# One core's gated transformer stack: gathering half of an expert layer's rows in one run, ahead of the next layer's first row shifts

## The chip, the cores and the metric

The kernel runs on one core of one Trainium2 chip. The metric is the device time of one execution in microseconds. The engines are TensorE (PE, whose weight loads show as PEld), VectorE (DVE), ScalarE (ACT), GpSimd (POOL) and SyncE (SP, which only starts transfers here).

## What is computed

Four layers over x of 16 batches by 256 rows by 128 features, float32. Each layer adds a gated cross-attention (16 heads of 8 features, 64 context rows per batch) and a gated feed-forward part, each on a layer-normed x. The reference, cut to the order of the parts:

```python
x = x + tanh(g_xattn[0]) * L0_xattn(layernorm(x), ctx)   # softmax over the heads
x = x + tanh(g_ffn[0])   * L0_ffn(layernorm(x))          # 8 experts, the 2 best per row, and a shared one
x = x + tanh(g_xattn[1]) * L1_xattn(layernorm(x), ctx)   # bias, mask, softmax over the keys
x = x + tanh(g_ffn[1])   * L1_ffn(layernorm(x))          # one ternary 128x128 matrix
...
x = x + tanh(g_ffn[3])   * L3_ffn(layernorm(x))          # 8 experts, the best one per row
```

The change sits between the second and the third of these lines. In `L0_ffn` a row's result is the sum of the outputs of its two experts, each times a weight, added to x.

## The kernel before

The 4096 rows of x stay in SBUF as 32 tiles of 128 rows. Four tiles make a chunk, so there are eight chunks; a batch is two tiles, so a chunk is two batches.

**Layer 0's experts.** Rows are sorted by expert: POOL scatters them to `sorted_x` in DRAM, SP loads groups of 512 sorted rows, PE, ACT and DVE run the expert on them, and SP stores the outputs to `sorted_y`. This is done for the first half of the rows (chunks 0 to 3), then for the second (chunks 4 to 7). When a half's stores have landed, POOL gathers each row's two expert outputs back into `xrows` with indirect DMAs, each of which brings one expert choice of one tile (128 rows by 128 features). A chunk has 4 tiles and 2 choices, so 8 gathers; a half has 32. `fetch` (line 1117) issues a chunk's gathers or a part of them, `fetch_half` (line 1129) first waits for the stores of the half. `combine` (line 1031) on DVE waits for a chunk's 8 gathers, adds them with 8 weighted sums (line 1042) to x and takes the statistics of the 4 tiles (line 369) for the layer norm. The first half's gathers and sums run beside the experts of the second half.

**The stream.** Layers 1 to 3 up to the last attention are one program of steps, written out by hand for each engine (`stream_tensor`, `stream_scalar`, `stream_vector`, `stream_gpsimd`; no scheduler moves anything). Step n runs from -4 to 49; batches are numbered through the layers, 16 to a layer. In step n

- PE turns the probabilities of batch n (line 1369), weighs values (line 1384), normalises a chunk's rows into columns (`norm_rows`, line 1338) and, at the end of the step, makes the scores of batch n + 2 (line 1358);
- DVE adds the bias to the two tiles of scores of batch n + 1 (`add_bias`, line 1577), takes the row maxima (`row_max`, line 1585), scales the outputs of batch n - 1 (lines 1590, 1594), adds the attention of batch n - 2 to x (`add_attention`, line 1602), and last, in the steps that `combine_at` names, runs a `combine` of the second half;
- POOL, in even steps, works out a chunk's means and inverse deviations (`spread`, lines 1673 to 1685), then subtracts the row maxima from the two tiles (`shift`, line 1664), with an addition of a bias row to x between them in odd steps (`add_row`, line 1691), and last, in the steps that `fetch_at` names, issues gathers of the second half;
- ACT exponentiates (line 1496), evacuates banks, and normalises the rows that `spread` prepared (`normalise`, line 1526).

PE can't run `norm_rows` of a chunk before ACT's `normalise`, and that not before POOL's `spread`. Each engine does its list in order. The shift of step n is what PE's line 1369 of step n + 1 waits for; PE's scores at the end of step n are what `add_bias` of step n + 1 waits for.

Of the second half's 32 gathers, the 8 of chunk 4 are issued in step -4, the first one, in which nothing is shifted yet; the other 24 come three at a time at the ends of steps -1 to 6. The sums of chunks 4, 5, 6 and 7 stand at the ends of DVE's steps 2, 4, 6 and 8. The layer norm of these chunks is prepared on POOL in steps 4, 6, 8 and 10.

Of the kernel before, what the change touches and what calls it, by code (L numbers as in the profile page):

```python
# [26 lines left out]
NC = NT // CH  # L27
# [66 lines left out]
def build(nc, ins, out, sorted_x, sorted_y):  # L94
    ctx = ExitStack()
    with ctx:
# [1020 lines left out]
        def fetch(pool, r, c, part):  # L1117

            nch = CHOICES[r]
            nt, s, k = CH * nch, c % 2, c // 2  # L1120
            if k and part[0] == 0:
                pool.wait_ge(s_ga[r][s], k * nt * 16)
            if r == 0 and c >= NC // 2 and part[0] == 0:
                pool.wait_ge(*FF[0].x(NC + c - NC // 2 + 1))
            at = c * nt % NT
            for m in part:
                nc.gpsimd.indirect_dma_start(fetched[:, at + m, :], None, sorted_y[c // (NC // 2)], bass.IndirectOffsetOnAxis(rows[:, c * nt + m:c * nt + m + 1], 0)).then_inc(s_ga[r][s], 16)  # L1127

        def fetch_half(pool, r, h, chunks):

            for s in range(2):
                pool.wait_ge(s_st[r][s], (h + 1) * GROUPS[r] // 4 * 16)
            for cc in chunks:
                fetch(pool, r, h * (NC // 2) + cc, range(CH * CHOICES[r]))
# [99 lines left out]
        def layer(n):  # L1234
            return 1 + n // B

        def query_norm(n):

            return (n + 4) // 2 if n % 2 == 0 and 0 <= (n + 4) // 2 < NB // 2 else None

        def ffn_norm(n):

            return (n - 4) // 2 if n % 2 == 0 and 0 <= (n - 4) // 2 < 2 * B // 2 else None
# [9 lines left out]

        def combine_at(n):

            return {2: 0, 4: 1, 6: 2, 8: 3}.get(n)

        def fetch_at(n):

            first = 3 * (n + 1)  # L1260
            return [(NC // 2 + 1 + k // 8, k % 8) for k in range(max(first, 0), min(first + 3, 24))] if n >= -1 else []

        def ternary_at(n):

# [33 lines left out]
        def inverted(n):  # L1298

            chunks = sorted(c % NC for c in (query_norm(n), ffn_norm(n)) if c is not None)  # L1300
            return slice(chunks[0], chunks[-1] + 1, max(chunks[-1] - chunks[0], 1)), len(chunks)
# [266 lines left out]
        def stream_vector(dve):  # L1568
# [66 lines left out]
            for n in range(FIRST, FINAL):  # L1635
                if 0 <= 2 * (n + AHEAD) - 2 < NU:
                    add_bias(2 * (n + AHEAD) - 2)
                    add_bias(2 * (n + AHEAD) - 1)
                    row_max(2 * (n + AHEAD) - 2)
                if 0 <= 2 * (n + AHEAD) - 1 < NU:  # L1640
                    row_max(2 * (n + AHEAD) - 1)
                if 0 <= n - 1 < NB:
                    scale_outputs(n - 1)
                if ternary_at(n) is not None:
                    add_ternary(ternary_at(n))
                if down_at(n) is not None:
                    add_four(down_at(n))
                if 0 <= n - 2 < NB:
                    add_attention(n - 2)
                if combine_at(n) is not None:  # L1650
                    combine(dve, 0, 1, combine_at(n))

        def stream_gpsimd(pool):

            steps = [0]

            def step(op):
                steps[0] += 1
                op.then_inc(s_lnp, 1)

            def shift(u):
                pool.wait_ge(s_max, u + 1)
                rows_ = ring[:, u % NS, :].rearrange("p (h k) -> p h k", k=SK)
                nc.gpsimd.tensor_tensor(rows_, rows_, mx[:, u % 4, 0:NH].rearrange("p h -> p h ()").broadcast_to([P, NH, SK]), ALU.subtract).then_inc(s_shift, 1)  # L1664

            def spread(n, use):

                if normed[use]:
                    pool.wait_ge(s_xn, normed[use])
                chunks, k = inverted(n)  # L1670
                rows_ = st[:].rearrange("p (c t) s -> p c t s", c=NC)[:, chunks]
                a2, dd = lna[:, 0:k], lnd[:, 0:k]
                step(nc.gpsimd.tensor_tensor(a2, rows_[:, :, :, 1:3], rows_[:, :, :, 4:6], ALU.add))
                step(nc.gpsimd.tensor_tensor(dd, rows_[:, :, :, 1], rows_[:, :, :, 4], ALU.subtract))
                pool.wait_ge(s_lnp, steps[0])
                step(nc.gpsimd.tensor_tensor(a2, a2, lnc[:].rearrange("p c -> p () () c").broadcast_to([P, k, CH, 2]), ALU.mult))
                step(nc.gpsimd.tensor_tensor(dd, dd, dd, ALU.mult))
                pool.wait_ge(s_lnp, steps[0])
                step(nc.gpsimd.tensor_scalar(dd, dd, 0.25, EPS, ALU.mult, ALU.add))
                pool.wait_ge(s_lnp, steps[0])  # L1680
                step(nc.gpsimd.tensor_tensor(dd, dd, a2[:, :, :, 1], ALU.add))
                pool.wait_ge(s_lnp, steps[0])
                step(nc.gpsimd.tensor_tensor(lnr[:, 0:k], dd, lnh[:, 0:k], ALU.pow))
                pool.wait_ge(s_lnp, steps[0])
                nc.gpsimd.tensor_tensor(lnb[:, 0:k], a2[:, :, :, 0], lnr[:, 0:k], ALU.mult).then_inc(s_rstd, 1)  # L1685

            def add_row(use, row, done):
                c = use[1]
                pool.wait_ge(s_xn, normed[use] + 1)
                xt = x[:, c % NC * CH:c % NC * CH + CH, :]  # L1690
                nc.gpsimd.tensor_tensor(xt, xt, row.rearrange("p d -> p () d").broadcast_to([P, CH, D]), ALU.add).then_inc(done, 1)

            pool.wait_ge(s_four, FOUR_SET)
            for n in range(FIRST, FINAL):
                cq, cf = query_norm(n), ffn_norm(n)
                lastq, lastf = query_norm(n - 1), ffn_norm(n - 2)
                if cq is not None:
                    pool.wait_ge(*((s_bn1, CH * (cq + 1)) if cq < NC else (s_bnq, CH * (cq - NC + 1))))
                if cf is not None:
                    pool.wait_ge(s_bnf, CH * (cf + 1))  # L1700
                if cq is not None or cf is not None:
                    spread(n, ("query", cq) if cq is not None else ("ffn", cf))
                if 0 <= 2 * (n + AHEAD) - 2 < NU:
                    shift(2 * (n + AHEAD) - 2)
                if lastf is not None and lastf >= B // 2:
                    add_row(("ffn", lastf), b2c[:], s_b2)
                if lastq is not None:
                    add_row(("query", lastq), bx[:, layer(2 * lastq) - 1, :], s_bx)
                if 0 <= 2 * (n + AHEAD) - 1 < NU:
                    shift(2 * (n + AHEAD) - 1)  # L1710
                if n == FIRST:
                    fetch_half(pool, 0, 1, range(1))
                for c, m in fetch_at(n):
                    fetch(pool, 0, c, range(m, m + 1))

        @block.tensor
        def _(pe):
# [58 lines left out]
        @block.gpsimd  # L1776
        def _(pool):
            pool.wait_ge(ld["ctx"], 16)
            pool.wait_ge(ld["const"], 9 * 16)
            pool.wait_ge(ld["attw"], 9 * 16)  # L1780
            pool.wait_ge(s_vz, 1)
            att_gpsimd(pool, 0)
            moe_gpsimd(pool, 0)
            stream_gpsimd(pool)
            moe_gpsimd(pool, 1)
# [61 lines left out]
```

## Time and profile before

| | |
|---|---|
| median of 3 runs | 1285.45 us (1282.76 to 1285.62) |
| the profiled execution, its own time | 1282.91 us |
| its span, first to last instruction | 1281.1 us |
| granted TensorE clock, mean of the span | 0.908 of full speed |
| busy: PE, DVE, ACT, POOL | 80%, 62%, 49%, 48% |

The busy shares are means over a program with very different stages: the profiled execution has layer 0 up to about 554 us, then the stream up to about 1050 us, then the experts of layer 3. The change touches only the stretch from about 557 to 670 us, so its worth is read from the rows of that stretch. In a timeline, a row's number in brackets is the idle time of the engine ahead of it, with what ended it; rows of one line that follow each other are merged (x8), and the us are then from the first's start to the last's end.

### The profile page before, as it was taken

The page shows a single profiled execution, that of the slowest core. Times are in us where ns is not written, and L with a number is a line of the kernel's source. Part 1 is how long each engine was busy: PE and PEld are TensorE (multiplying, and loading weights), DVE is VectorE, ACT ScalarE, POOL GpSimd, SP SyncE. Part 2 cuts the span into 40 slices and gives each one's busy share as a digit, 9 for nine tenths or more (in the row PEclk, how much of TensorE's full clock was granted, in tenths as well). Part 3 has the DMA queues.
Part 4 walks back from the last instruction along what each step waited for, and adds up shares of the span by engine and source line. Part 5 has one row for each costly group of instructions (what it writes and reads, how often), then busy time and mean ns, then how long its engine had stood idle before and what let it go on. Part 6 is the DMA issues. An engine that isn't in the chain of part 4 may idle for free.

```text
span 1281.1 us, 26151 instructions
## 1 busy us (share of the span) xinstructions
PE 1028.0 (80%) x9004; PEld 830.6 (65%) x9004; DVE 790.0 (62%) x1698; ACT 632.4 (49%) x1448; POOL 610.2 (48%) x652
## 2 busy tenths in 40 slices
PE   0599999645997999948789899999999985319980
PEld 0477677543777999935567676777777764309980
DVE  2899999535007567827899877455564883415651
ACT  1544444331224666647567776565655553206650
POOL 0244544304777007258867777445454561074314
PEclk9799999856998999989899999999999996559995
DMA  8910000000111224210000000000400000022323
GB/s 243 288 44 1 1 1 2 1 0 27 62 46 52 70 68 117 70 34 21 22 9 2 1 2 2 2 1 2 149 2 1 2 2 1 1 66 75 86 70 99
DMA packets 75428, 55.81 MB, mean 44 GB/s; under 512 B 7363, under 2 KB 68419, under 8 KB 75204
## 3 DMA queue, kind: packets, MB, share of 16 engines
q1 hardware_dynamic: 69188, 41.92, 11.4%
q0 software_dynamic: 6144, 12.60, 3.3%
q8 instruction: 61, 1.00, 0.3%
q14 instruction: 35, 0.29, 0.1%
HBM read 32.48 MB, written 22.02 MB: 43 GB/s over the span
## 4 chain that ended last, share of the span: by engine, by line
PE 64%; DVE 15%; issue 7%; ACT 5%; POOL 5%; SPq 1%; DMA 1%; DVEq 1%; ACTq 0%; POOLq 0%
PE psS L969 8%; PE psO L975 8%; PE psT L1369 5%; PE psO L1433 4%; PE psS L1425 4%; PE psO L1384 3%; PE psS L1358 3%; PE psO L898 3%; PE psS L890 2%; PE psM L464 2%; DVE rden L682 2%; POOL xrows L1127 2%; DVE x L1042 2%; PE psO L1391 2%; DVE ring L670 2%
## 5 line engine op out<-in xcount | busy, mean ns | idle before, releaser
L1664 POOL TENSOR_TENSOR ring<-ring,mx 128x1024 f32<-128x1024 f32 x96 | 182.2, 1905 | 131.7 <-DVE mx L1585 131.3
L1496 ACT ACTIVATE pT<-psT 128x512 f32<-128x512 f32 x192 | 114.5, 596 | 148.4 <-PE psT L1369 148.1
L1020 ACT ACTIVATE pT<-psS,b1copy 128x128 f32<-128x128 f32 x512 | 145.9, 368 | 84.6 <-PE psS L969 84.5
L1127 POOL DMA_INDIRECT xrows<-sorted_y,rows x96 | 93.1, 970 | 188.0 <-DMA sorted_y<-pT 135.5
L969 PE MATMUL psS<-ring 128*128 128x128 f32 x1024 | 138.6, 279 | 10.5 <-DVE ring L1060 9.7
L1577 DVE TENSOR_TENSOR ring<-psS,bias 128x1024 f32<-128x1024 f32 x96 | 112.9, 1218 | 46.2 <-PE psS L1358 45.7
L975 PE MATMUL psO<-ring,pT 128*128 128x128 f32 x1024 | 137.2, 278 | 0.7 <-ACT pT L1020 0.7
L1369 PE MATMUL psT<-ident,ring 128*128 128x128 f32 x768 | 122.4, 282 | 17.8 <-ACT pT L1496 10.9
L969 PEld LDWEIGHTS psS<-ring 128*128 128x128 f32 x1024 | 126.9, 195 | 12.5 <-DVE ring L1060 6.8
L744 POOL TENSOR_TENSOR ring<-ring,rden 128x1024 f32<-128x1024 f32 x32 | 75.3, 2354 | 114.6 <-DVE rden L684 114.6
L975 PEld LDWEIGHTS psO<-ring,pT 128*128 128x128 f32 x1024 | 126.4, 194 | 1.3 <-ACT pT L1020 1.3
L1369 PEld LDWEIGHTS psT<-ident,ring 128*128 128x128 f32 x768 | 85.4, 142 | 60.8 <-issue 36.9
L1057 DVE COPY ring<-w 128x512 f32 x128 | 60.4, 472 | 88.5 <-PE psO L975 66.8
L1585 DVE TENSOR_REDUCE mx<-ring 128x16 f32<-128x1024 f32 x96 | 112.0, 1208 | 0.0
L1160 POOL DMA_INDIRECT sorted_x<-late,ix x96 | 93.4, 973 | 37.0 <-issue 24.1
L632 ACT ACTIVATE pT<-psT 128x512 f32<-128x512 f32 x64 | 38.2, 597 | 75.5 <-PE psT L548 75.5
L1526 ACT ACTIVATE xn<-x,lnb,lnr 128x128 f32<-128x128 f32 x160 | 65.8, 493 | 11.8 <-POOL lnb L1685 11.8
L1624 DVE TENSOR_TENSOR x<-psO,x 128x512 f32<-128x512 f32 x16 | 11.1, 691 | 85.5 <-PE psO L1433 85.5
L682 DVE TENSOR_REDUCE rden<-ring 128x64 f32<-128x1024 f32 x32 | 61.4, 1918 | 0.0
L1433 PE MATMUL psO<-w,xrows 128*128 128x128 f32 x512 | 59.9, 275 | 0.3 <-ACT vblk L1518 0.3
L1433 PEld LDWEIGHTS psO<-w,xrows 128*128 128x128 f32 x512 | 58.4, 192 | 0.5 <-issue 0.5
L1425 PE MATMUL psS<-w 128*128 128x512 f32 x128 | 57.6, 592 | 0.0
(230 smaller groups left out, 2096.9 us busy)
## 6 DMA issues: line engine op xcount, KB each, us to landing
w<-w_dram SPq DMA_DIRECT2D x34, 256.0 KB, 6.0
ring<-sorted_x SPq DMA_DIRECT2D x32, 256.0 KB, 3.1
sorted_y<-pT SPq DMA_DIRECT2D x32, 256.0 KB, 2.3
sorted_x<-late SPq DMA_DIRECT2D x20, 256.0 KB, 3.7
out_dram<-x SPq DMA_DIRECT2D x1, 2048.0 KB, 8.7
sorted_x<-late,ix POOLq DMA_INDIRECT x96, 2.2
xrows<-sorted_y,rows POOLq DMA_INDIRECT x96, 2.5
ctxz<-ctxz_dram SPq DMA_DIRECT2D x1, 1056.0 KB, 11.9
```

Of the source, the lines that this page charges most:

```text
L969: mm = nc.tensor.matmul(psS[:, t % 2, f * P:(f + 1) * P], wcopy[:, t, 0, f, :], xgT[:, s, t * P:(t + 1) * P], start=True, stop=True)
L975: mm = nc.tensor.matmul(psO[:, s, t * P:(t + 1) * P], hs[:, t % 2, f, :], wcopy[:, t, 1, f, :], start=(f == 0), stop=(f == nf - 1))
L1020: op = nc.scalar.activation(hs[:, t % 2, f, :], psS[:, t % 2, f * P:(f + 1) * P], func, bias=b1copy[:, t, f:f + 1])
L1127: nc.gpsimd.indirect_dma_start(fetched[:, at + m, :], None, sorted_y[c // (NC // 2)], bass.IndirectOffsetOnAxis(rows[:, c * nt + m:c * nt ...
L1160: nc.gpsimd.indirect_dma_start(sorted_x[h], bass.IndirectOffsetOnAxis(ix[:, s, m:m + 1], 0), xstage[:, s, m // nch, :], None).then_inc(s_s ...
L1369: mm = nc.tensor.transpose(psT[:, i * P:(i + 1) * P], ring[:, u % NS, p * P:(p + 1) * P], ident[:])
L1425: nc.tensor.matmul(psS[:, k, :], w21[:, e, f * P:(f + 1) * P], xf[c % 2], start=True, stop=True).then_inc(s_up, 1)
L1433: mm = nc.tensor.matmul(psB[:, t * P:(t + 1) * P], fourT[:, i % 2, k, t * P:(t + 1) * P], w22[:, e, f, :], start=(k == 0), stop=(k == 3))
L1496: nc.scalar.activation(pT[:, u % 2, 4 * h:4 * h + 4, :].rearrange("p a q -> p (a q)"), psT[:, :], ACT.Exp).then_inc(s_pT, 1)
L1577: nc.vector.tensor_tensor(ring[:, u % NS, :].rearrange("p (g h k) -> p g h k", g=NG, h=GH), psS[:, :, qt * 256:(qt + 1) * 256].rearrange(" ...
L1585: nc.vector.tensor_reduce(mx[:, u % 4, 0:NH], ring[:, u % NS, :].rearrange("p (h k) -> p h k", k=SK), AXX, ALU.max).then_inc(s_max, 1)
L1664: nc.gpsimd.tensor_tensor(rows_, rows_, mx[:, u % 4, 0:NH].rearrange("p h -> p h ()").broadcast_to([P, NH, SK]), ALU.subtract).then_inc(s_ ...
```

## The change

Two places change. `combine_at` names steps 0, 1, 2, 3 in place of 2, 4, 6, 8. `fetch_at` goes, and `fetch_half` at the end of POOL's step -4 gathers all four chunks of the second half and not just the first. Nothing else moves; the number of instructions stays the same.

```diff
         def combine_at(n):
-            return {2: 0, 4: 1, 6: 2, 8: 3}.get(n)
-
-        def fetch_at(n):
-
-            first = 3 * (n + 1)
-            return [(NC // 2 + 1 + k // 8, k % 8) for k in range(max(first, 0), min(first + 3, 24))] if n >= -1 else []
+            return {0: 0, 1: 1, 2: 2, 3: 3}.get(n)
...
                 if n == FIRST:
-                    fetch_half(pool, 0, 1, range(1))
-                for c, m in fetch_at(n):
-                    fetch(pool, 0, c, range(m, m + 1))
+                    fetch_half(pool, 0, 1, range(NC // 2))
```

After the change the file is shorter, so a line below the first place has a number that is 5 lower (`shift` is line 1659), below the second 7 lower.

POOL before, from the end of step -4 (L1127 are gathers, L1691 is `add_row` of step -3, L1673 the first instruction of step -2's `spread`):

```order
L1685 TENSOR_TENSOR lnb<-lna,lnr 128x4 [waits norm_steps]
L1127 DMA xrows<-sorted_y,rows 128x128 [waits fetch0_0,ffn0_x,sorted_store0_1,sorted_store0_0]
L1127 DMA xrows<-sorted_y,rows 128x128 x7
L1691 TENSOR_TENSOR x<-x,bx 128x512 [waits normed]
L1673 TENSOR_TENSOR lna<-st 128x8 [waits normed,stats_after_experts]
```

POOL at the same place with the change (L1680, L1686 and L1668 are the former L1685, L1691 and L1673):

```order
L1680 TENSOR_TENSOR lnb<-lna,lnr 128x4 [waits norm_steps]
L1127 DMA xrows<-sorted_y,rows 128x128 [waits fetch0_0,ffn0_x,sorted_store0_1,sorted_store0_0]
L1127 DMA xrows<-sorted_y,rows 128x128 x7
L1127 DMA xrows<-sorted_y,rows 128x128 [waits ffn0_x,fetch0_1]
L1127 DMA xrows<-sorted_y,rows 128x128 x7
L1127 DMA xrows<-sorted_y,rows 128x128 [waits ffn0_x,fetch0_0]
L1127 DMA xrows<-sorted_y,rows 128x128 x7
L1127 DMA xrows<-sorted_y,rows 128x128 [waits ffn0_x,fetch0_1]
L1127 DMA xrows<-sorted_y,rows 128x128 x7
L1686 TENSOR_TENSOR x<-x,bx 128x512 [waits normed]
L1668 TENSOR_TENSOR lna<-st 128x8 [waits normed,stats_after_experts]
```

The 24 gathers of chunks 5 to 7 now stand ahead of `add_row` and of step -2's `spread`, and ahead of every shift of the stream; the groups of three at the ends of steps -1 to 6 are gone.

DVE before, steps 0 and 1 and the beginning of step 2:

```order
L1577 TENSOR_TENSOR ring<-psS,bias 128x1024 x2
L1585 TENSOR_REDUCE mx<-ring 128x16 x2
L1577 TENSOR_TENSOR ring<-psS,bias 128x1024 x2
L1585 TENSOR_REDUCE mx<-ring 128x16 x2
L1590 RECIPROCAL rc<-psO 128x32
L1594 TENSOR_TENSOR vraw<-psO,rc 128x256
L1577 TENSOR_TENSOR ring<-psS,bias 128x1024 x2
```

DVE in the same steps with the change (line numbers 5 lower, L1042 and L369 as before):

```order
L1572 TENSOR_TENSOR ring<-psS,bias 128x1024 x2
L1580 TENSOR_REDUCE mx<-ring 128x16 x2
L1042 SCALAR_TENSOR_TENSOR x<-xrows,pw,x 128x128 x8
L369 BN_STATS st<-x 128x6 x4
L1572 TENSOR_TENSOR ring<-psS,bias 128x1024 x2
L1580 TENSOR_REDUCE mx<-ring 128x16 x2
L1585 RECIPROCAL rc<-psO 128x32
L1589 TENSOR_TENSOR vraw<-psO,rc 128x256
L1042 SCALAR_TENSOR_TENSOR x<-xrows,pw,x 128x128 x8
L369 BN_STATS st<-x 128x6 x4
L1572 TENSOR_TENSOR ring<-psS,bias 128x1024 x2
```

A chunk's sums and statistics now stand at the end of each of steps 0 to 3, ahead of the next step's `add_bias`; the ends of steps 4, 6 and 8 have none any more.

## Rows read from the trace of the kernel before

**Rows 1.** The page: span, and busy time of each engine (us, share of the span, instructions).

```profile
span 1281.1 us, 26151 instructions
...
PE 1028.0 (80%) x9004; PEld 830.6 (65%) x9004; DVE 790.0 (62%) x1698; ACT 632.4 (49%) x1448; POOL 610.2 (48%) x652
```

**Rows 2.** Chain of waits from 545 to 680 us: start us, us, what.

```profile
554.12 2.30 DMA sorted_y<-pT
...
566.07 0.94 POOL xrows L1127
567.04 1.27 POOL x L1691
569.70 1.06 POOL lnr L1683
```

**Rows 3.** Timelines of ACT, then PE: start us, us, instruction, idle time before and its releaser.

```profile
571.06 1.65 ACT L1526 ACTIVATE xn<-x,lnb,lnr 128x128 f32<-128x128 f32 x4 [11.25 <-POOL lnb L1685]
572.76 1.12 PE L1338 MATMUL psO<-ident,xn 128*128 128x128 f32 x4 [11.12 <-ACT xn L1526]
```

**Rows 4.** POOL groups, 478 to 518 us: count, busy us, mean ns, idle us before.

```profile
L1127 POOL DMA_INDIRECT xrows<-sorted_y,rows x32 | 30.8, 962 | 76.3 <-DMA sorted_y<-pT 66.8 <-issue 9.4
```

**Rows 5.** Timeline of POOL: first gather, shift of step -1, shifts of step 0.

```profile
557.19 1.08 POOL L1127 DMA_INDIRECT xrows<-sorted_y,rows  x1 [35.34 <-DMA sorted_y<-pT]
...
570.98 1.90 POOL L1664 TENSOR_TENSOR ring<-ring,mx 128x1024 f32<-128x1024 f32 x1
...
582.44 3.76 POOL L1664 TENSOR_TENSOR ring<-ring,mx 128x1024 f32<-128x1024 f32 x2
```

**Rows 6.** Timeline of DVE, steps 0 to 13 of the stream.

```profile
578.73 2.36 DVE L1577 TENSOR_TENSOR ring<-psS,bias 128x1024 f32<-128x1024 f32 x2 [12.97 <-PE psS L1358]
...
594.17 2.36 DVE L1577 TENSOR_TENSOR ring<-psS,bias 128x1024 f32<-128x1024 f32 x2 [3.58 <-PE psS L1358]
...
600.45 5.46 DVE L1042 SCALAR_TENSOR_TENSOR x<-xrows,pw,x 128x128 f32<-128x128 f32 x8
605.95 0.87 DVE L369 BATCH_NORM_STATS2 st<-x 128x6 f32<-128x128 f32 x4
606.73 2.34 DVE L1577 TENSOR_TENSOR ring<-psS,bias 128x1024 f32<-128x1024 f32 x2
...
611.24 0.35 DVE L1590 RECIPROCAL rc<-psO 128x32 f32<-128x32 f32 x1
...
611.96 0.48 DVE L1602 SCALAR_TENSOR_TENSOR x<-psM,tg,x 128x256 f32<-128x256 f32 x1
...
614.93 2.35 DVE L1577 TENSOR_TENSOR ring<-psS,bias 128x1024 f32<-128x1024 f32 x2 [1.97 <-PE psS L1358]
...
628.12 2.33 DVE L1577 TENSOR_TENSOR ring<-psS,bias 128x1024 f32<-128x1024 f32 x2
...
636.75 2.36 DVE L1577 TENSOR_TENSOR ring<-psS,bias 128x1024 f32<-128x1024 f32 x2 [2.40 <-PE psS L1358]
...
665.89 2.30 DVE L1042 SCALAR_TENSOR_TENSOR x<-xrows,pw,x 128x128 f32<-128x128 f32 x8
...
669.01 2.34 DVE L1577 TENSOR_TENSOR ring<-psS,bias 128x1024 f32<-128x1024 f32 x2
...
699.68 2.35 DVE L1577 TENSOR_TENSOR ring<-psS,bias 128x1024 f32<-128x1024 f32 x2 [0.68 <-PE psS L1358]
```

**Rows 7.** Timeline of POOL beside steps 2 and 3.

```profile
601.35 3.89 POOL L1664 TENSOR_TENSOR ring<-ring,mx 128x1024 f32<-128x1024 f32 x2
...
610.28 1.90 POOL L1664 TENSOR_TENSOR ring<-ring,mx 128x1024 f32<-128x1024 f32 x1 [1.17 <-DVE mx L1585]
...
613.37 1.90 POOL L1664 TENSOR_TENSOR ring<-ring,mx 128x1024 f32<-128x1024 f32 x1
```

**Rows 8.** Windows: us, busy us of PE, PEld, DVE, ACT, POOL, granted clock, DMA share, GB/s.

```profile
565.00:570.00 5.00, 0.00 (x0) 0.00 (x0) 0.75 (x1) 0.00 (x0) 4.34 (x10) 0.50 0.15 39
...
610.00:620.00 10.00, 7.81 (x72) 5.22 (x73) 7.93 (x13) 3.18 (x8) 8.77 (x11) 0.83 0.08 20
```

## The prediction

> **What bounds the kernel now.** I looked first at the page [rows 1]. No engine is busy for the whole span, so the shares tell little about one stretch: POOL is busy 48% on the average and still sets the pace where the change is made. I then followed the chain of waits through that stretch [rows 2]. It leaves the experts with SP's last store of the second half (554.12 us), then runs through POOL alone: gathers up to 566.07 + 0.94, the bias row at 567.04, the inverse deviation of step -2's `spread` at 569.70. Only then do ACT and PE go on, and their timelines say how long they stood [rows 3]: ACT was idle for 11.25 us because of POOL's `lnb`, PE for 11.12 us because of ACT. So at the start of the stream everything waits for POOL's list, in order, and what is put ahead in that list is paid in full.
>
> The price of a gather on POOL comes from the first half, where 32 stand in one run [rows 4]: 30.8 us busy and 9.4 us between them, (30.8 + 9.4) / 32 = 1.256 us each. The last part of the view is POOL's own timeline [rows 5]: first gather of the second half at 557.19 us, step -1's shift at 570.98, step 0's shifts at 582.44.
>
> Further on the bound changes. DVE's timeline shows where a step begins, by its `add_bias` [rows 6]. Steps 0 to 8, from 578.73 to 669.01 us, take 90.28 us. A step without sums or gathers takes (699.68 - 669.01) / 4 = 7.67 us (steps 9 to 12). Step 3, with gathers and no sums, takes 8.20 (606.73 to 614.93), step 5 takes 8.63 (628.12 to 636.75). Step 2, with sums, takes 12.56 (594.17 to 606.73), and step 4 takes 13.19 (614.93 to 628.12). So in this stretch a step is long where DVE has the sums, much more than where POOL has gathers.
>
> **The change part by part.** Against the profiled execution's own 1282.91 us.
>
> *The 24 gathers put in front.* They stand on POOL behind chunk 4's eight and ahead of the first `add_row`, of step -2's `spread` and of all shifts. 24 x 1.256 = **+30.1 us**, all of it on the path, since nothing covers it: ACT and PE are the engines that wait [rows 3], DVE stands for PE's scores already (12.97 us ahead of 578.73) [rows 6]. Scores, biases and maxima of step -1 are done before and stay where they are; step -1's shift moves from 570.98 to about 601.1 us, step 0's `add_bias` from 578.73 to about 608.9. The semaphores in the run cost nothing: chunk 6 waits for chunk 4's landing, and eight gathers of chunk 5 (10 us) stand between; the same pattern ran in the first half at the price above.
>
> *The gathers taken out of steps -1 to 6, and the sums moved.* These go together, because they decide the length of steps 0 to 8. POOL loses 24 x 1.256 us of work, but what a step gives back is only what DVE and PE don't need anyway.
>
> Steps 0 to 3 now each have a combine. DVE's work ahead of it is 4.51 us in step 0 (two biases, two maxima, 606.73 to 611.24 in step 3's rows), 5.23 in step 1 (outputs are scaled too, up to 611.96) and 6.28 in steps 2 and 3 (attention added too, 594.17 to 600.45) [rows 6]. Behind that come the 8 sums and the statistics, whose price has two known ends: 3.12 us in step 8, where no shift runs beside them (665.89 to 669.01), and 6.28 in step 2 (600.45 to 606.73), where POOL's two shifts do, 601.35 to 605.24 [rows 6, 7]. A sum, 0.29 us by itself (2.30 / 8), evidently stands still while POOL subtracts: all sums of step 2 were over 0.67 us after the shifts. So for four steps: 22.3 + 4 x 3.12 = 34.8 us at the least, 22.3 + 4 x 6.28 = 47.4 at the most.
>
> Which of the two depends on when the shifts run. With no gathers ahead of them they follow DVE's maximum at once, 3.55 us behind the step's beginning (606.73 to 610.28 in step 3); in an even step both are over at 3.55 + 3.76 = 7.31, in an odd one, with the bias row between them, at 8.54 (613.37 + 1.90 - 606.73) [rows 5 to 7]. Letting one sum slip in wherever one POOL instruction ends, and adding 0.8 us of statistics: step 0 starts its sums at 4.51, one slips in at 5.43, seven run from 7.31: 10.15 us. Step 1 starts at 5.23, two slip in, six run from 8.54: 11.1. Step 2 starts at 6.28, eight run from 7.31: 10.4. Step 3 starts at 6.28, one slips in, seven run from 8.54: 11.4. Together 43.1 us, which I take.
>
> Steps 4 to 8 have neither sums nor gathers. Steps 9 to 12 would make them 5 x 7.67 = 38.4, step 5 5 x 8.63 = 43.2. I take the mean of steps 3 and 5, 8.4, nearest in place and content (keys and values of the next layer are made there too, and each follows a step that ran late): 42.1 us.
>
> So steps 0 to 8 take 43.1 + 42.1 = 85.2 against 90.28: **-5.1 us**. The bounds are 34.8 + 38.4 = 73.2 (-17.1) and 47.4 + 43.2 = 90.6 (+0.3).
>
> *What costs nothing.* The earlier sums let the layer norms of chunks 4 to 7 be prepared no sooner, since these stand in steps 4 to 10 of POOL's list. The first combine waits for nothing: it begins about 613 us, and the gathers are issued by 597.
>
> **Sum:** 1282.91 + 30.1 - 5.1 = 1307.9, bounds 1282.91 + 13.0 = 1295.9 and 1282.91 + 30.4 = 1313.3. The median of the runs shown is 2.54 us above the profiled execution; on that footing the forecast is **1310.5 us**. Later stages follow from the stream's chain and give nothing back. By more than 0.3% (3.9 us) either way the measurement can tell it from no change.
>
> A rule weighed. In the run of 32, a gather occupies POOL for 1.256 us [rows 4]. The Trainium skill, page "DMA: Bandwidth & Descriptors", section "Anatomy of one DMA — SWDGE (gpsimd) path", puts the roughly 2 us of such a transfer mostly into the completion receipt, and says of descriptor generation that one "can emit a lot of descriptors before the incremental cost shows up". By its 50 ns of dispatch the run would cost some 1 us more and the sum would be an estimated 1279. The trace does not agree: the cost shows up with every gather.
>
> **The rivals.**
>
> *Burst for nothing (faster).* If gathers put in one run overlapped on POOL, the start would move by next to nothing and the 5.1 us of the steps would be won: 1277.8, on the median 1280.3. It is faster by over 3.9 us only where a further gather holds POOL for less than (5.1 - 3.9) / 24 = 0.05 us. Against it stand all 32 gathers of the first half at 1.256 us [rows 4]. I give it 1%. This is the case that the page's sentence above would make.
>
> *POOL is the bound throughout (faster).* For it: POOL is busy 4.34 of 5 us from 565 us and 8.77 of 10 from 610 [rows 8]. Then the order of its list would not matter, the steps would give back the 30.1 us, and three combines, no longer beside late shifts, (those of steps 2, 4 and 6, priced as step 2) would win 3 x (6.28 - 3.12) = 9.5 us: 1273.4, on the median 1276. It decides where steps 0 to 8 fall under 60 us, 6.7 each. Against it: DVE alone needs 34.8 us in steps 0 to 3 even with free sums, and steps 9 to 12, where POOL has no gathers, still take 7.67. Half of such a return would leave about no change: 4% for each of the two.
>
> *PE at the lower clock (slower still).* PE would stand idle for some 41 us (11.1 + 30.1). Its granted clock was 0.50 between 565 and 570, where it had nothing to do, so half of full speed (1.2 GHz of 2.4), and 0.83 between 610 and 620, with PE busy 7.81 of the 10 us [rows 8]. That dip lost 0.17 x 10 = 1.7 us of full speed. Steps 0 to 3 would now all be bound by DVE and leave PE idle in each; if each has such a dip and it lies on the path, that is 4 x 1.7 = +6.8 us: 1317.3. For it: the dip came in just such a stretch, behind a step with sums. Against: there DVE was the later one, and much of a slower PE hides behind it. 13%.
>
> *The change doesn't do what it says:* the gathers can't be held back behind a semaphore, as worked out above; I give it nothing.
>
> **How the numbers follow.** Forecast 78%, lower clock 13%, POOL throughout 4%, no change 4%, free burst 1%. Faster by over 0.3%: 5%; within: 4%; slower: 91%. The range begins between the lower bound of the sum on its two footings (1295.9, and 1298.4 on the median) and reaches up to the clock's case: 1297 to 1318.
>
> **What would show it.** In the profile after: 32 gathers in a row from about 557 to 597 us; PE and ACT idle for 41 us, not 11; step 0's `add_bias` at about 609 us and step 9's at about 694 (669.01 + 25.1); the sums in steps 0 to 3 between 2.3 and 5.5 us. I'm wrong if step 9 begins before 685 us (then DVE's sums or the plain steps were cheaper than I took them) or after 701 (clock, or sums that hold up more than DVE), or if the run of gathers ends before 590.

## The result, and the profile after

The changed kernel takes 1307.88 us, median of 4 runs (1306.3 to 1309.23), against 1284.11 us (4 runs, 1280.36 to 1285.62) for the kernel before in the same comparison: ratio 1.0187, 95% interval 1.0167 to 1.0208. It is slower, by 23.8 us; the interval lies clear of 1. Its profiled execution took 1306.3 us, 23.4 us more than the profiled one of before (1282.91).

The page, as [rows 1]: the busy time of every engine is within 1.2 us of what it was. What changed is when the work is done.

```profile
span 1304.5 us, 26151 instructions
...
PE 1027.8 (79%) x9004; PEld 830.8 (64%) x9004; DVE 790.5 (61%) x1698; ACT 633.1 (49%) x1448; POOL 609.0 (47%) x652
```

The chain of waits from 550 to 630 us, as [rows 2] (start us, us, what; "issue" is time without a wait that the profile shows):

```profile
553.83 2.29 DMA sorted_y<-pT
...
594.49 0.94 POOL xrows L1127
595.43 0.30 issue
595.73 0.94 POOL xrows L1127
...
596.70 1.27 POOL x L1686
...
600.72 1.66 ACT xn L1521 x4
...
606.29 2.06 PE psS L1353 x16
608.38 2.36 DVE ring L1572 x2
610.74 2.25 DVE mx L1580 x2
612.99 3.45 DVE x L1042 x4
616.47 1.15 DVE x L1042 x4
```

Read from the top: the store lands, and then for 40 us the path is a string of gathers, each 0.94 us and 0.30 us of issue. From 600.72 it passes over ACT and PE, and at 608.38 it goes over to DVE. POOL's groups from 556 to 598 us (columns as in [rows 4]) count the run, and POOL's timeline (columns as in [rows 5]) shows what was behind it: the bias row, which stood at 567.04 before [rows 2], and the shift of step -1, at 570.98 before [rows 5].

```profile
L1127 POOL DMA_INDIRECT xrows<-sorted_y,rows x32 | 30.3, 948 | 44.8 <-DMA sorted_y<-pT 35.3 <-issue 9.4
```

```profile
556.89 1.08 POOL L1127 DMA_INDIRECT xrows<-sorted_y,rows  x1 [35.33 <-DMA sorted_y<-pT]
...
596.70 1.27 POOL L1686 TENSOR_TENSOR x<-x,bx 128x512 f32<-128x512 f32 x1
...
600.64 1.90 POOL L1659 TENSOR_TENSOR ring<-ring,mx 128x1024 f32<-128x1024 f32 x1
...
611.95 3.81 POOL L1659 TENSOR_TENSOR ring<-ring,mx 128x1024 f32<-128x1024 f32 x2 [3.63 <-DVE mx L1580]
```

Timelines of ACT, then PE, as [rows 3]: both stood for 41 us in place of 11.

```profile
600.72 1.65 ACT L1521 ACTIVATE xn<-x,lnb,lnr 128x128 f32<-128x128 f32 x4 [41.20 <-POOL lnb L1680]
602.42 1.11 PE L1333 MATMUL psO<-ident,xn 128*128 128x128 f32 x4 [41.08 <-ACT xn L1521]
```

DVE's timeline, as [rows 6] (L1572 is `add_bias` and begins a step; L1042 are a chunk's sums):

```profile
560.85 2.36 DVE L1572 TENSOR_TENSOR ring<-psS,bias 128x1024 f32<-128x1024 f32 x2 [6.50 <-PE psS L1353]
...
608.38 2.36 DVE L1572 TENSOR_TENSOR ring<-psS,bias 128x1024 f32<-128x1024 f32 x2 [42.92 <-PE psS L1353]
...
612.91 4.70 DVE L1042 SCALAR_TENSOR_TENSOR x<-xrows,pw,x 128x128 f32<-128x128 f32 x8
...
618.43 2.34 DVE L1572 TENSOR_TENSOR ring<-psS,bias 128x1024 f32<-128x1024 f32 x2
...
623.66 5.00 DVE L1042 SCALAR_TENSOR_TENSOR x<-xrows,pw,x 128x128 f32<-128x128 f32 x8
...
629.48 2.34 DVE L1572 TENSOR_TENSOR ring<-psS,bias 128x1024 f32<-128x1024 f32 x2
...
635.62 3.27 DVE L1042 SCALAR_TENSOR_TENSOR x<-xrows,pw,x 128x128 f32<-128x128 f32 x8
...
639.72 2.34 DVE L1572 TENSOR_TENSOR ring<-psS,bias 128x1024 f32<-128x1024 f32 x2
...
646.02 4.23 DVE L1042 SCALAR_TENSOR_TENSOR x<-xrows,pw,x 128x128 f32<-128x128 f32 x8
...
651.07 2.34 DVE L1572 TENSOR_TENSOR ring<-psS,bias 128x1024 f32<-128x1024 f32 x2
...
659.33 2.36 DVE L1572 TENSOR_TENSOR ring<-psS,bias 128x1024 f32<-128x1024 f32 x2 [2.03 <-PE psS L1353]
...
691.63 2.36 DVE L1572 TENSOR_TENSOR ring<-psS,bias 128x1024 f32<-128x1024 f32 x2 [0.67 <-PE psS L1353]
```

The difference can be cut into three pieces at the beginnings of steps -1, 0, 4 and 9, each the beginning of the step's `add_bias`. Those of before are in [rows 6], except step -1's:

```profile
561.14 2.35 DVE L1577 TENSOR_TENSOR ring<-psS,bias 128x1024 f32<-128x1024 f32 x2 [6.50 <-PE psS L1358]
```

Step -1 begins at 561.14 us before and 560.85 after, step 0 at 578.73 and 608.38, step 4 at 614.93 and 651.07, step 9 at 669.01 and 691.63:

| | before | after | difference |
|---|---|---|---|
| step -1 (the gathers in front lie in it) | 17.59 | 47.53 | +29.94 |
| steps 0 to 3 | 36.20 | 42.69 | +6.49 |
| steps 4 to 8 | 54.08 | 40.56 | -13.52 |

The last two together are 6.49 - 13.52 = -7.03 us, and +29.94 - 7.03 = +22.9 us is nearly the whole 23.4 us.

Windows of after (columns as in [rows 8]; the sum is over the ten windows of 10 us from 570 to 670):

```profile
580.00:590.00 10.00, 0.00 (x0) 0.00 (x0) 0.00 (x0) 0.00 (x0) 7.56 (x9) 0.50 0.21 53
...
610.00:620.00 10.00, 7.39 (x79) 4.93 (x80) 9.93 (x17) 8.16 (x16) 3.81 (x2) 1.00 0.00 0
...
630.00:640.00 10.00, 6.05 (x51) 4.05 (x54) 9.86 (x22) 5.41 (x11) 3.89 (x3) 0.66 0.01 2
...
sum 100.00, PE 53.16 PEld 38.13 DVE 56.92 ACT 43.96 POOL 65.10; mean PE 5.32 PEld 3.81 DVE 5.69 ACT 4.40 POOL 6.51
```

From 580 to 590 us POOL works alone. In the four windows from 610 to 650 us DVE is busy 9.83 to 9.93 of 10 us, and POOL 3.81 to 7.62. Before, POOL was busy 8.77 of 10 from 610 to 620 us [rows 8]. It had been nearly full in this stretch (82.56 of 100 us from 570 to 670, and the 0.3 us ahead of each gather on top) and is so no longer; DVE now has next to no idle time in steps 0 to 3, and POOL's freed time is left unused.

### The profile page after: what moved, and what is told of

Read it like the earlier page. It is cut to its first block, busy times and chain, and to the rows that moved or that the text cites. A ratio compares the mean times of both kernels' runs of the same rounds, so it can differ in the third digit from the quotient of the medians.

```text
span 1304.5 us, 26151 instructions
## 1 busy us (share of the span) xinstructions
PE 1027.8 (79%) x9004; PEld 830.8 (64%) x9004; DVE 790.5 (61%) x1698; ACT 633.1 (49%) x1448; POOL 609.0 (47%) x652
## 4 chain that ended last, share of the span: by engine, by line
PE 64%; DVE 14%; issue 7%; POOL 6%; ACT 5%; SPq 1%; DMA 1%; DVEq 1%; ACTq 0%; POOLq 0%
PE psS L969 8%; PE psO L975 8%; PE psT L1364 5%; PE psO L1428 4%; PE psS L1420 4%; PE psO L1379 3%; PE psS L1353 3%; POOL xrows L1127 3%; PE psO L898 3%; PE psS L890 2%; PE psM L464 2%; DVE rden L682 2%; PE psO L1386 2%; DVE ring L670 2%; PE psT L548 2%
## 5 line engine op out<-in xcount | busy, mean ns | idle before, releaser
L1127 POOL DMA_INDIRECT xrows<-sorted_y,rows x96 | 92.0, 958 | 189.5 <-DMA sorted_y<-pT 135.9
L1572 DVE TENSOR_TENSOR ring<-psS,bias 128x1024 f32<-128x1024 f32 x96 | 113.0, 1219 | 70.5 <-PE psS L1353 70.0
L969 PE MATMUL psS<-ring 128*128 128x128 f32 x1024 | 138.6, 279 | 10.9 <-DVE ring L1060 10.2
L1057 DVE COPY ring<-w 128x512 f32 x128 | 59.8, 467 | 86.9 <-PE psO L975 66.1
L1619 DVE TENSOR_TENSOR x<-psO,x 128x512 f32<-128x512 f32 x16 | 11.1, 692 | 85.5 <-PE psO L1428 85.5
L1060 DVE COPY ring<-w 128x512 f32 x128 | 59.7, 466 | 0.0
```

Source lines behind the costliest of these rows:

```text
L969: mm = nc.tensor.matmul(psS[:, t % 2, f * P:(f + 1) * P], wcopy[:, t, 0, f, :], xgT[:, s, t * P:(t + 1) * P], start=True, stop=True)
L1572: nc.vector.tensor_tensor(ring[:, u % NS, :].rearrange("p (g h k) -> p g h k", g=NG, h=GH), psS[:, :, qt * 256:(qt + 1) * 256].rearrange(" ...
```

## The experiments

Every time below is against the kernel before on the same chip (medians 1284.93, 1284.47 and 1283.49 us in the three studies); a ratio is estimated from the single runs and can differ by 0.1% from the quotient of the medians. My theory is the prediction's: a gather in front costs its 1.25 us in full, and steps 0 to 8 give back little, because DVE needs the time anyway. The rivals were that the price comes from the moved sums, or from PE's clock after the long gap, or that a gather is this dear only in the place in front. The opposite change, no gather in front at all, asks whether the same price can be won back. Line numbers differ by a few between the variants (`add_bias` is L1572 in the changed kernel, L1576 in most variants). In the diffs a `-` line is that of the changed kernel, or, from `none_in_front` on, that of the kernel before; lines that say the same in numbers (`combine_at`, `fetch_at`) are partly left out.

**burst_sums_back: the gathers in front alone, the sums where they were.**

```diff
-            return {0: 0, 1: 1, 2: 2, 3: 3}.get(n)
+            return {2: 0, 4: 1, 6: 2, 8: 3}.get(n)
```

> All 32 gathers in one run as in the changed kernel, but the sums back at the ends of steps 2, 4, 6 and 8. My theory: the run of gathers costs its 30 us at the start whatever the sums do, so step 0's add_bias comes at about 608 us; the four sums then stand in even steps only, where the two shifts are over at 7.3 us from the step's beginning, and take about 3.3 us each in place of 4.7, 5.0, 3.3 and 4.2: some 4 us less than the changed kernel, so +20 us against the kernel before (+18 to +22). Rival 1, the 7 us that the changed kernel gave back in steps 0 to 8 come from the sums having moved: +30. Rival 2, the place of the sums is worth nothing: +24.

Measured: 1306.79 us, ratio 1.0166 (1.0142 to 1.019), +21.9 us. Step -1 takes 47.52 us as after the whole change, steps 0 to 8 take 82.04 (83.25 with the sums moved). So the moved sums are no part of the price that shows: they make the steps 1.2 us longer, and I had expected 4. They are no part of the give-back either: that comes with the gathers being gone from between the shifts. POOL then subtracts as soon as DVE has a maximum, and the sums meet fewer shifts. They took 5.46, 5.46, 5.58 and 2.30 us before, 18.8 together, and 3.16, 4.02, 3.47 and 2.30 here, 12.95. That is 5.85 us less, beside the 8.24 us that the steps won. How much of the one makes up the other isn't shown: in the changed kernel the sums take 17.20 us, 4.25 more than here, and the steps are only 1.2 us longer.

**sixteen_in_front: half of the dose.** Sixteen gathers in front, the rest in steps 1 to 6, the sums in steps 2, 4, 6 and 8 as before.

```diff
-                    fetch_half(pool, 0, 1, range(NC // 2))
+                    fetch_half(pool, 0, 1, range(2))
+                for c, m in fetch_at(n):
+                    fetch(pool, 0, c, range(m, m + 1))
```

> Chunks 4 and 5 (16 gathers) in step -4, the other 16 at the steps where the kernel before has them (1 to 6), sums at 2, 4, 6 and 8. My theory: 8 gathers more ahead of the shifts are 8 x 1.25 = 10 us on the path, and steps -1 to 1, which lose them, give back little since DVE and PE set their length: step 0's add_bias at about 589 us and +8 us against the kernel before (+6 to +10). Rival, POOL's sum of work is the bound and its order is worth nothing: 0.

Measured: 1291.56 us, ratio 1.0045 (1.0028 to 1.0062), +6.6 us. Step -1 takes 27.55 us, 9.96 more than before: 8 more gathers, 1.245 us each. The price at the start is a straight line through 8, 16 and 32 gathers.

**burst_after_shifts: the same run of gathers in another place.** Eight in step -4, and 24 in one run behind the shifts of step -1; the sums in steps 0 to 3 as in the changed kernel.

```diff
-                    fetch_half(pool, 0, 1, range(NC // 2))
+                    fetch_half(pool, 0, 1, range(1))
+                for c, m in fetch_at(n):
+                    fetch(pool, 0, c, range(m, m + 1))
```

> 8 gathers in step -4 as before, the other 24 in one run at the end of POOL's step -1, behind step -2's spread and step -1's shifts; sums at 0, 1, 2, 3. My theory: the run is on the path wherever a shift is queued behind it, but here step -1's shifts, step 0's scores and the ramp of PE and ACT go ahead first: step 0's add_bias stays at about 579 us, the stall moves to step 0's shift (about 612 us in place of 582) and some 10 us of it are covered by work that could run: +16 us against the kernel before (+12 to +20). Rival 1, only the spread that stands behind the run makes it dear: +5 or less. Rival 2, it costs the same wherever it stands: +24.

Measured: 1298.31 us, ratio 1.0105 (1.0088 to 1.0122), +13.4 us. In DVE's timeline step 0 begins where it did before, but step 1, at 586.68, comes to a stop. PE's timeline, below it, says what for: step 0's shift.

```profile
579.00 2.35 DVE L1576 TENSOR_TENSOR ring<-psS,bias 128x1024 f32<-128x1024 f32 x2 [12.96 <-PE psS L1357]
...
615.81 0.36 DVE L1589 RECIPROCAL rc<-psO 128x32 f32<-128x32 f32 x1 [24.54 <-PE psO L1390]
```

```profile
610.89 1.12 PE L1368 MATMUL psT<-ident,ring 128*128 128x128 f32 x4 [25.63 <-POOL ring L1663]
```

The run goes from 576.40 to 606.19 us, and step 0's shifts begin at 608.93 (582.44 before [rows 5]). Steps 0 and 1 together take 41.59 us. The changed kernel, which has the same sums there and no gathers, takes 21.10, so the 24 gathers of 1.25 us, 30 together, cost about 20.5. The steps behind give part of it back, having no gathers any more. So a run of gathers is paid wherever a shift that others wait for stands behind it, but not everywhere at the same price: here step 0's work, and the sums, which meet fewer shifts (2.34 and 3.22 us in place of 4.70 and 5.00), cover about a third of it, as I had expected, and the whole costs +13.4 us and not +23.8. In front of the first `spread` no engine has such work left.

**burst_sums_in_gap: fill the gap with the sums.** All gathers in front as in the change, all four chunks' sums at the end of step -1, where DVE only waits.

```diff
-            return {0: 0, 1: 1, 2: 2, 3: 3}.get(n)
+            return {-1: (0, 1, 2, 3)}.get(n, ())
...
-                if combine_at(n) is not None:
-                    combine(dve, 0, 1, combine_at(n))
+                for cc in combine_at(n):
+                    combine(dve, 0, 1, cc)
```

> The run of 32 gathers, and all four sums at the end of DVE's step -1, where DVE stands idle for 43 us while POOL gathers. My theory: the sums run beside gathers and not beside shifts, so each chunk's 8 sums take 2.3 us; steps 0 to 3 lose them and fall from 42.7 us to about 30; +11 us against the kernel before (+9 to +14), with step 0's add_bias still at 608 us. Rival, steps 0 to 3 are bound by something else (PE, or the clock) and the sums are hidden there: +22 to +24.

Measured: 1297.84 us, ratio 1.0103 (1.0086 to 1.012), +12.9 us. Timeline of DVE in that kernel:

```profile
568.53 2.33 DVE L1042 SCALAR_TENSOR_TENSOR x<-xrows,pw,x 128x128 f32<-128x128 f32 x8 [2.77 <-DMA xrows<-sorted_y,rows]
...
598.69 2.31 DVE L1042 SCALAR_TENSOR_TENSOR x<-xrows,pw,x 128x128 f32<-128x128 f32 x8 [6.74 <-DMA xrows<-sorted_y,rows]
...
609.10 2.36 DVE L1576 TENSOR_TENSOR ring<-psS,bias 128x1024 f32<-128x1024 f32 x2 [7.19 <-PE psS L1357]
```

Beside gathers the 8 sums take 2.3 to 2.4 us each time, beside shifts 3.3 to 5.0 in the changed kernel. Step -1 takes 47.95 us (47.53 in the changed kernel), so the sums cost next to nothing there. Steps 0 to 3 take 31.74 us where the changed kernel needs 42.69. Those 10.9 us are the sums, and they are the difference between the two kernels' excesses over before (23.8 and 12.9). What is left, +12.9 us, is the 30 us of the gap less what steps 0 to 8 give back, which now take 71.85 us against 90.28 before.

**burst_clock_kept: does the price come from PE's clock?** 176 multiplications that nobody reads, on PE in the gap (each shows as two in the timeline).

```diff
+WARM = 176
...
             def norm_rows(use):
+                if use == ("query", 1):
+                    for _ in range(WARM):
+                        nc.tensor.matmul(psT[:, 0:P], ident[:], ident[:], start=True, stop=True)
```

> The changed kernel with 176 matmuls of the identity into a bank that is free then, on PE ahead of the second chunk's norm_rows, where PE waits 41 us for the run of gathers. My theory: the granted clock stays at full speed through the wait, and only norm_rows, values and scores of step -1, which ran at half speed, get shorter, by about 2.4 us on the path: step 0's add_bias at 606 in place of 608.4 us, and -2 us against the changed kernel, so about +21.5 us against the kernel before. Rival, the lower clock after the long wait is the larger part of the change's price: -7 us or more against the changed kernel (+17 or less).

Measured: 1304.74 us, ratio 1.0166 (1.0151 to 1.018), +20.3 us. That is 3.5 us less than after the change, with intervals that still overlap. Timeline of PE in that kernel, the filling and the scores behind it:

```profile
562.21 41.06 PE L1333 MATMUL psT<-ident 128*128 128x128 f32 x352
...
605.91 1.15 PE L1357 MATMUL psS<-xnT,qTs 32*128 32x256 f32 x16
```

The scores took 2.06 us in the chain of after, at a granted clock of 0.50 to 0.58 (600 to 610 us), half of full speed (1.2 GHz of 2.4); here they take 1.15 at 1.00. Step -1 takes 45.28 us, 2.25 less. Of the later steps two are longer than in the changed kernel (step 4: 8.63 against 8.26, step 5: 9.09 against 8.34), and the clock is 0.71 there from 650 to 660 us, where the changed kernel has 0.85. So the clock is worth 2.25 us at the start, of which 1.1 are left at step 9, and no large part of the price.

**none_in_front: no gather ahead of the shifts at all.** All 32 in steps -1 to 8, two to four a step, the sums in steps 3, 5, 7 and 9; POOL waits for the stores only at the end of step -2.

```diff
-            return {2: 0, 4: 1, 6: 2, 8: 3}.get(n)
+            return {3: 0, 5: 1, 7: 2, 9: 3}.get(n)
...
+            return [(NC // 2 + k // 8, k % 8) for k in {-1: (0, 1, 2, 3), 0: (4, 5, 6), 1: (7, 8, 9, 10), 2: (11, 12), 3: (13, 14, 15, 16), 4: (17, 18), 5: (19, 20, 21, 22), 6: (23, 24), 7: (25, 26, 27, 28), 8: (29, 30, 31)}.get(n, ())]
...
-                if n == FIRST:
-                    fetch_half(pool, 0, 1, range(1))
+                if n == -2:
+                    fetch_half(pool, 0, 1, range(0))
```

> The opposite of the change: no gather ahead of the shifts (POOL waits for the stores after step -2's spread), all 32 at the ends of steps -1 to 8 (4, 3, 4, 2, 4, 2, 4, 2, 4, 3), sums at 3, 5, 7 and 9. My theory, that each gather ahead of the first shift costs 1.25 us on the path: step 0's add_bias comes 10 us or more earlier than in the kernel before (about 566 to 569 us), and the 8 gathers and later sums take some of it back in steps 0 to 9: -2 to -5 us against the kernel before. Rival, POOL's sum of work is the bound of this stretch: 0 or slower.

Measured: 1282.42 us, ratio 0.9993 (0.9983 to 1.0003): no difference that shows, at the edge of what I had expected. Yet the start was won. Timeline of DVE, the beginnings of steps -1, 0 and 1:

```profile
563.15 2.35 DVE L1576 TENSOR_TENSOR ring<-psS,bias 128x1024 f32<-128x1024 f32 x2 [5.76 <-PE psS L1357]
567.68 2.34 DVE L1576 TENSOR_TENSOR ring<-psS,bias 128x1024 f32<-128x1024 f32 x2
578.14 2.35 DVE L1576 TENSOR_TENSOR ring<-psS,bias 128x1024 f32<-128x1024 f32 x2 [5.87 <-PE psS L1357]
```

Step -1 takes 4.53 us in place of 17.59, 13.06 less. By the beginning of step 14 (706.87 us, before 707.53) only 2.7 us of that are left: 143.72 us from step -1 to step 14 against 146.39. The sums of the windows from 570 to 670 us say why. First the kernel before, then this one:

```profile
sum 100.00, PE 77.60 PEld 57.23 DVE 77.43 ACT 63.49 POOL 82.56; mean PE 7.76 PEld 5.72 DVE 7.74 ACT 6.35 POOL 8.26
```

```profile
sum 100.00, PE 81.32 PEld 60.38 DVE 71.21 ACT 62.42 POOL 88.99; mean PE 8.13 PEld 6.04 DVE 7.12 ACT 6.24 POOL 8.90
```

POOL is busy 88.99 of 100 us, and the 0.3 us ahead of each gather come on top, so it is nearly full: it stands for another engine only once in steps 0 to 8, 0.52 us for a maximum. It is now the bound of these steps, and pays there for what it no longer pays in front. The granted clock was lower in some windows too (0.66 from 580 to 590 us, 1.00 before), but as POOL hardly waits for anybody, a faster PE would not have helped it.

**none_in_front_early_sums: the same with the sums in steps 2, 4, 6 and 9** and the gathers in step with them (their line is left out).

```diff
-            return {3: 0, 5: 1, 7: 2, 9: 3}.get(n)
+            return {2: 0, 4: 1, 6: 2, 9: 3}.get(n)
```

> No gather in front, 32 at the ends of steps -1 to 8 (3, 4, 1, 5, 3, 6, 4, 2, 3, 1), sums at 2, 4, 6 and 9. As for the kernel with no gather in front: -2 to -5 us against the kernel before by my theory, 0 or slower by the rival that POOL's sum of work decides.

Measured: 1281.69 us, ratio 0.9982 (0.9973 to 0.9992), -2.8 us, within the expectation. Two of its sums took 5.59 and 5.62 us, two 2.32 and 2.31.

**first_sum_in_gap: a version meant to beat both.** Eight gathers in front as in the kernel before, their sums in the gap that these leave on DVE, and the other 24 spread over steps -1 to 8.

```diff
-            return {2: 0, 4: 1, 6: 2, 8: 3}.get(n)
+            return {-1: 0, 4: 1, 7: 2, 9: 3}.get(n)
...
+            return [(NC // 2 + k // 8, k % 8) for k in {-1: (8, 9, 10), 0: (11, 12), 1: (13, 14, 15), 2: (16,), 3: (17,), 4: (18, 19, 20, 21), 5: (22,), 6: (23, 24, 25, 26), 7: (27,), 8: (28, 29, 30, 31)}.get(n, ())]
```

> 8 gathers in front as in the kernel before; chunk 4's sums at the end of step -1, in DVE's 13 us gap; the other 24 gathers spread unevenly (3, 2, 3, 1, 1, 4, 1, 4, 1, 4 at steps -1 to 8, most in odd steps, which have no spread), sums at 4, 7 and 9. My theory: the sums of step -1 take 2.3 us and are hidden, step 2 falls from 12.6 to about 7.3 us, some of that is taken back where gathers stand ahead of a shift: -3 to -5 us against the kernel before. Rival, a sum that is saved is only replaced by POOL's gathers: 0.

Measured: 1281.1 us (11 runs), ratio 0.9973 (0.9964 to 0.9982), -3.4 us. In a later study, under the label first_sum_in_gap_again:

> first_sum_in_gap unchanged, for a comparison on the same chip as first_sum_gap_clock: 3.4 us below the kernel before again (ratio 0.9964 to 0.9982).

Measured: 1280.25 us (12 runs), ratio 0.9975 (0.9966 to 0.9983), -3.2 us. The gain is repeated, and the best found, small as it is; its interval overlaps that of none_in_front_early_sums. Chunk 4's sums take 2.3 us in the gap:

```profile
569.42 2.31 DVE L1042 SCALAR_TENSOR_TENSOR x<-xrows,pw,x 128x128 f32<-128x128 f32 x8 [2.93 <-DMA xrows<-sorted_y,rows]
```

**first_sum_gap_clock: the same with 44 multiplications in the shorter gap.**

```diff
+WARM = 44
...
             def norm_rows(use):
+                if use == ("query", 1):
+                    for _ in range(WARM):
+                        nc.tensor.matmul(psT[:, 0:P], ident[:], ident[:], start=True, stop=True)
```

> The kernel first_sum_in_gap with 44 multiplications of the identity by itself on PE ahead of the second chunk's norm_rows, where PE stands for 11 us (176 of them took 41.06 us, so 44 take 10.3). If PE's lower clock behind the gap is on the path, step 0's add_bias comes about 2 us earlier, as with the 176 ones after the long gap, and the time is 2 us below first_sum_in_gap, some 5 to 6 us below the kernel before (0.9955 to 0.9965). If the short gap costs nothing by the clock, the time is that of first_sum_in_gap, 3.4 us below before.

Measured: 1280.29 us, ratio 0.9974 (0.9961 to 0.9986), the time of first_sum_in_gap_again beside it (1280.25). My first expectation failed, though its mechanism is there. PE's timeline, then the window in which it was lost:

```profile
562.90 11.61 PE L1337 MATMUL psT<-ident 128*128 128x128 f32 x88
...
576.91 1.15 PE L1361 MATMUL psS<-xnT,qTs 32*128 32x256 f32 x16
```

```profile
600.00:610.00 10.00, 7.23 (x69) 5.40 (x62) 5.80 (x8) 7.02 (x14) 9.56 (x10) 0.83 0.03 7
```

The scores ran at full clock and step -1 took 15.55 us, against 17.61 without the filling: 2.06 won. But step 3 took 11.80 against 8.88, in a window with a clock of 0.83 where the unfilled kernel has 1.00, and at step 10 the two are 110.97 and 110.48 us from the beginning of step -1. The traces show why an earlier PE could win little: POOL's list was no sooner through. The shifts of step 2 begin 43.21 us behind POOL's first gather with the filling and 42.96 without, and PE, early, stood for them before it went on at the lower clock:

```profile
603.77 1.03 PE L1372 MATMUL psT<-ident,ring 128*128 128x128 f32 x4 [2.51 <-POOL ring L1667]
```

Unfilled, PE stood 0.64 us there, and the same four matmuls took 0.65. Whether the filling itself brings the later dip wasn't tried.

## Why the prediction was right

Its signs came out: 32 gathers in a row to 596.67 us (597 forecast), step 0's `add_bias` at 608.38 (609), step 9's at 691.63 (694), the sums between 3.27 and 5.00 us.

*The 24 gathers in front, +30.1 us.* Right: step -1 is 29.94 us longer. The rows say it twice, in the run (32 gathers, (30.3 + 9.4) / 32 = 1.24 us each) and in the idle time of ACT and PE (41.20 and 41.08 us). That the price belongs to the gathers is shown by the dose (+9.96 us for 8, -13.06 with none in front), and that it hangs on what waits behind them by burst_after_shifts, where a third of it is covered.

*Steps 0 to 3, 43.1 us.* Right: 10.05, 11.05, 10.24 and 11.35 us, together 42.69, against 10.15, 11.1, 10.4 and 11.4. The manner was right too. In the chain of after, the first four sums of step 0 take 3.45 us, up to 0.68 us behind the end of the shifts (611.95 to 615.76), and the other four take 1.15. The Trainium skill, page "SBUF — State Buffer", section "Who interferes with whom", gives this as a rule: a DVE instruction with two SBUF inputs contends with a GpSimd instruction that reads SBUF, and the ports that they share are an exclusive lock. The trace agrees, and shows the price: eight sums take 2.3 us where no shift runs, up to 5.0 beside shifts.

*Steps 4 to 8, 42.1 us.* The one term that was mis-sized: they measured 8.26, 8.34, 8.33, 7.85 and 7.78, together 40.56. I took 8.4 for each, the mean of steps 3 and 5 of before, which still had gathers behind their shifts; the last two are close to the plain 7.67. Which of the things that differ makes the first three 0.6 us longer wasn't tried.

*The sum.* Predicted 1307.9 us on the footing of the profiled execution, measured 1306.3: 1.9 us less in the steps and 0.2 less at the start, 0.5 more elsewhere. The other 1.0 us between 1310.5 and 1307.88 is the footing: the median of before stood 2.54 us above its profiled execution, that of after 1.58.

*The rivals.* Burst for nothing: refuted by every run with another number in front. The Trainium skill, page "DMA: Bandwidth & Descriptors", section "Anatomy of one DMA — SWDGE (gpsimd) path", has many descriptors emitted before the cost shows. It speaks of descriptors, and no run varied them within a gather; from one gather to the next nothing is saved: the last of 32 costs the same 0.94 + 0.30 us as the second. POOL the bound throughout: refuted for the changed kernel, where POOL is busy 34.0 of the 60 us from 610 us on and the steps still take 7.8 us and more. But none_in_front shows that POOL does become the bound when all gathers stand between the shifts, and before, it was close to that: in the windows from 570 to 670 us it stood only 4.9 us for DVE's maxima. The lower clock: two dips came in steps 0 to 4, not one in each step. The one from 630 to 640 us (0.66) did not lie on the path, since DVE was busy 9.86 of 10 us there. The one from 650 to 660 (0.85) did: the scores that end step 4 took 2.09 us in place of 1.15, and step 5's `add_bias` stood 2.03 us for them. The kernel before has two such scores of 2.09 us, ahead of steps 4 and 6, where `add_bias` stood 1.97 and 2.40 us [rows 6]. Of the half clock at the start, 2.25 us lie on the path, but the kernel before has the same restart: the four matmuls of `norm_rows` took 1.12 us there [rows 3] and 1.11 after, 0.66 in first_sum_gap_clock. So the clock adds nothing to the price that shows.

## What to carry to other kernels

Before work is moved ahead in an engine's list, ask who waits for the item that now comes later: here every engine waited for POOL's first `spread` and shifts, so 24 gathers of 1.25 us were paid in full, and the time they left free later stood on an engine that was no longer the bound. Judge the room from the windows of that stretch, not from the page: POOL at 48% on the average was at 83% where it mattered, which is also why taking the gathers out of the front won 13 us and gave 10 of them back. A gap that can't be closed is worth filling with work of the engines that wait in it (four sums, 10.9 us).

## What the runs showed of the hardware that I had not expected

- The time that PE wins by keeping its clock through a gap was lost again: 2.06 us at the start in first_sum_gap_clock, none left ten steps on, where POOL's list set the pace; 2.25 us in burst_clock_kept, where step 9 begins 129.65 us behind step -1 against 130.78 without it, 1.1 us left.
- DVE's sums beside POOL's gathers took what they take alone (2.31 to 2.37 us for eight in burst_sums_in_gap, 2.30 alone [rows 6]), and the gathers kept their 1.25 us (the first and the last of the 32 begin 38.98 us apart, 38.84 without the sums), so the two hardly hinder each other. Beside POOL's additions and subtractions the same sums took up to 2.6 times as long (6.10 us in first_sum_in_gap_again).
